# Extra transposes on TensorE in four of its waits in a quantised-linear and expert kernel

## The edit

A helper `stay_busy(into, times)` transposes the identity into the first 128 columns of a PSUM bank, `times` times, without a semaphore. It is called in four places: 40 times ahead of the waits of `c1(0, 0)` (bank 5), 20 times ahead of the wait of `c1(1, 0)` (bank 7), and in `quantised_t` for row 0 of batch 0, after the wait for ScalarE's copy of the factors and before the wait for the first rounded row: 40 times in layer 1 (bank 0) and 28 times in layer 2 (bank 2). What is written is not read; the later work of the same bank overwrites it.

```diff
@@ -745,10 +745,19 @@
+            def stay_busy(into, times):
+
+                for _ in range(times):
+                    transpose(into[:, 0:P], ident[:, :], ident[:, :])
+
             def c1(t, half):
 
                 b, r = t // ROWS, t % ROWS
                 if half == 0:
+                    if t == 0:
+                        stay_busy(bank[5], 40)
+                    elif t == 1:
+                        stay_busy(bank[7], 20)
                     if t == 0:
                         pe.wait_ge(s["ready1"], 1)
                         pe.wait_ge(s["ready3"], 1)
@@ -813,6 +822,8 @@
                 if n == 0:
                     pe.wait_ge(s[f"s_copied{L}"], b + 1)
+                    if b == 0:
+                        stay_busy(bank_of(b, L, 0), (40, 28)[L - 1])
                 pe.wait_ge(s[scaled], ROWS * b + r + 1)
```

## What the kernel has to compute

```python
def _smooth_quant_linear(x, w):
    s = jnp.sqrt(jnp.maximum(amax_x, EPS) / jnp.maximum(amax_w, EPS))   # column maxima
    xs = x / s
    ws = w * s
    x_q = jnp.clip(jnp.round(xs / x_scale), -QMAX, QMAX)                # row scales
    w_q = jnp.clip(jnp.round(ws / w_scale), -QMAX, QMAX)
    return x_q @ w_q.T * x_scale * w_scale.T
x = x + jnp.tanh(g_xattn[0]) * _L0_xattn_ref(_layernorm(x), fside, ctx)
```

```python
x = x + jnp.tanh(g_ffn[0]) * _L0_ffn_ref(_layernorm(x), ...)
```

## The kernel as it stood

| | us |
|---|---|
| three executions | 893.54, 901.99, 902.14 |
| their median | 901.99 |
| the profiled execution | 893.16 |
| its span, first to last instruction | 891.4 |
| around the span | 1.76 |
| TensorE busy in the span | 776.3 |
| VectorE, ScalarE, GpSimd busy | 449.3, 301.4, 526.2 |
| mean granted TensorE clock, 1 is 2.4 GHz | 0.943 |

### One profiled run, no edit

One profiled execution on the slowest core, in us unless ns is written; L12 is line 12 of the kernel. 1 busy time (PEld: TensorE's weight loads), 2 busy tenths in 40 slices (PEclk: granted clock), 3 DMA queues, 4 the chain that ended last, 5 costly groups with the idle time before them and its releaser, 6 DMA issues.

```text
span 891.4 us, 16696 instructions
## 1 busy us (share of the span) xinstructions
PE 776.3 (87%) x4484; PEld 691.3 (78%) x4485; DVE 449.3 (50%) x901; ACT 301.4 (34%) x586; POOL 526.2 (59%) x377
## 2 busy tenths in 40 slices
PE   4558479987797979999999999998899999899992
PEld 3435367766585869999999999997799999789991
DVE  5998688879866543333433343332233333233331
ACT  1537247266433222322332332332232332223220
POOL 1323567485756881240786751776870487878882
PEclk9787779999889999999999999998899999989997
DMA  8355483497123434252465454464553368869999
GB/s 304 104 187 199 154 314 136 169 376 269 62 91 138 177 116 145 74 173 86 141 199 180 148 151 134 148 193 127 163 181 104 116 201 186 179 138 218 220 202 284
DMA packets 68857, 153.53 MB, mean 172 GB/s; under 512 B 6720, under 2 KB 8768, under 8 KB 68832
## 3 DMA queue, kind: packets, MB, share of 16 engines
q0 software_dynamic: 24400, 70.86, 30.2%
q1 hardware_dynamic: 32768, 59.03, 19.5%
q10 hardware_dynamic: 11664, 23.33, 7.2%
HBM read 85.43 MB, written 67.76 MB: 172 GB/s over the span
## 4 chain that ended last, share of the span: by engine, by line
PE 49%; POOL 20%; DVE 15%; issue 6%; ACT 4%; DMA 2%; ACTq 2%; POOLq 1%; SPq 0%; DVEq 0%
PE bank L710 25%; PE bank L727 12%; POOL acc L679 10%; POOL ring_lo L500 4%; PE bank L1150 3%; PE bank L823 2%; PE bank L718 2%; PE bank L735 2%; POOL dispatched L556 2%; ACTq L1309 2%; POOL ring_hi L498 2%; DVE amax L1636 1%; PE bank L841 1%; POOL ring_lo L515 1%; ACT wa L1243 1%
## 5 line engine op out<-in xcount | busy, mean ns | idle before, releaser
L710 PE MATMUL bank<-ring_hi,xr_hi 128*128 x632 | 163.0, 339 | 14.5 <-DVE xr_lo L2082 14.5
L710 PE MATMUL bank<-ring_lo,xr_hi 128*128 x632 | 155.2, 327 | 0.0
L710 PE MATMUL bank<-ring_hi,xr_lo 128*128 x632 | 155.0, 327 | 0.0
L498 POOL CAST ring_hi<-raw 128x1408 fp32r<-128x1408 f32 x34 | 47.0, 1383 | 161.6 <-PE bank L710 146.1
L710 PEld LDWEIGHTS bank<-ring_hi,xr_hi 128*128 128x128 f32 x632 | 110.5, 192 | 22.7 <-issue 16.4
L1206 ACT ACTIVATE ht_hi<-bank 128x384 fp32r<-128x384 f32 x95 | 46.6, 491 | 233.8 <-PE bank L718 229.8
L2091 DVE TENSOR_TENSOR ht_lo<-bank,ht_hi 128x384 fp32r<-128x384 f32 x79 | 44.1, 558 | 154.8 <-ACT ht_hi L1206 154.7
L727 PE MATMUL bank<-ring_hi,ht_hi 112*128 (+3 forms) x285 | 114.8, 403 | 4.0 <-ACT spare L1301 2.7
L679 POOL DMA_INDIRECT acc<-expert_out,out_row x64 | 99.1, 1549 | 23.3 <-issue 23.3
L710 PEld LDWEIGHTS bank<-ring_hi,xr_lo 128*128 128x128 f32 x632 | 112.9, 191 | 0.0
L710 PEld LDWEIGHTS bank<-ring_lo,xr_hi 128*128 128x128 f32 x632 | 112.7, 191 | 0.0
(11 more groups left out here) (229 smaller groups left out, 1278.2 us busy)
## 6 DMA issues: line engine op xcount, KB each, us to landing
raw<-in_L_ffn_w_routed_dram POOLq DMA_DIRECT2D x32, 704.0 KB, 4.8
x_in<-dispatched SPq DMA_DIRECT2D x79, 264.0 KB, 2.9
expert_out<-zero_rows ACTq DMA_DIRECT2D x9, 2304.0 KB, 17.2
expert_out<-y_out SPq DMA_DIRECT2D x79, 256.0 KB, 2.0
raw<-in_L_ffn_w_routed_dram POOLq DMA_DIRECT2D x16, 448.0 KB, 4.2
dispatched<-zero_rows SPq DMA_DIRECT2D x1, 4224.0 KB, 29.8
acc<-in_x_dram SPq DMA_DIRECT2D x4, 1024.0 KB, 11.4
raw<-in_L_ffn_w_routed_dram POOLq DMA_DIRECT2D x16, 256.0 KB, 4.1
```

Source lines behind the costliest of these rows:

```text
L498: g.tensor_copy(hi, raw13[:, :, m, :]).then_inc(s[rounded], 1)
L710: last = mm(outs[m], half[:, c * P:(c + 1) * P], ring13(w, slot_at, c, m), start=(c == 0 and half is x_hi and w is ring13_hi), stop=(c == ...
```

## Timing with the edit

Run time went down by 0.5%.

The kernel after took 891.68 us (median of 20 executions, 888.85 to 899.04), the kernel before on the same chip 899.86 us (20 executions, 892.35 to 902.15). The ratio on record is 0.995, with an interval of 0.9926 to 0.9975: 0.5% of 899.86 is 4.5 us, with ends at 2.2 and 6.7. It isn't the ratio of the two medians, which would be 0.991, but both are within 1% of no change.

A forecast was written before the change was run, and what follows sets the result against it. Bound: first-phase waits in series with TensorE, often at half clock, ahead of a TensorE-full second phase. 1.1 + 0.9 + 0 + 1.4 = 3.4 us off 897.6, halfway between profiled execution and median, gave 894.2 us; range 886 to 901.

The forecast's parts named there:

- Place A: Layer 1 of batch 0, 40 transposes: ScalarE's two pairs of copies end sooner; 1.1 us, ends 0.7 and 1.5.
- a fall after the first is possible: At A, the clock may fall after ScalarE's first pair of copies, so 1.1 us was taken instead of 1.5.
- through the first only: At A, the full clock lasts through ScalarE's first pair of copies only: 0.7 us gained.
- Place B: Layer 2 of batch 0, 28 transposes: first row blocks faster at full clock; 0.9 us, bounded at 0 and 2.5.
- Should move with them: Argument against the gain given back: VectorE's and ScalarE's waits follow from the same ScalarE steps and shift along.
- Place C: Ahead of c1(0, 0), 40 transposes: matmuls up to 2 us sooner, but nothing on the path, 0 us.
- Place D: Ahead of c1(1, 0), 20 transposes: full-clock matmuls bring VectorE's next step sooner; 1.4 us, between 1.1 and 2.8.
- the row of the wait: At D, VectorE's wait of 1.11 us for the result of c1(1, 0), taken as the least gain there.
- no row tells which the next executions take: Executions shown lie on two levels 8.8 us apart; which level the next ones take was held unknown.
- The held clock: Rival: clock stays full through all work behind the bursts; gain 6.8 us, 886.4 or halfway 890.8; chance 0.20.
- The gain given back: Rival: earlier TensorE results meet a waiting VectorE or a ScalarE issuing clearing transfers; all 3.4 us go; chance 0.20.
- The overlong bursts: Rival: the bursts run at half clock and outlast their waits; 4.2 us slower, 897.4 or halfway 901.8; chance 0.07.

The follow-up runs named there:

- kernel with no burst ahead of 314 us: Kernel after without its four bursts, instead 20 transposes at the end of TensorE's first phase, ahead of tile 0: 899.13 us, ratio 1.003.
- the move: VectorE's four steps for the output rows moved ahead of low_rows(0, 0): before with it 893.92 us, after 891.96, after with longer bursts 890.06.
- second trace of after: The kernel after, unchanged, run and profiled once more: 892.23 us, ratio 0.9965; its profiled execution 893.5 us.
- the four kernels of the first set: Kernel after with D alone, all but D, A and B at 60 and 46, D alone at 60: means 892.31, 893.63, 890.65, 893.47 us.
- the first with bursts at more waits: Kernel after with bursts at nine first-phase waits, among them 34 transposes ahead of the tokens of batch 2, layer 2: 892.7 us, ratio 0.9955.

## Review

### Why the prediction was right or wrong

**The time** was near, 894.2 against 891.68, and the sum of 3.4 us lies beside 3.6 us of the profiled executions and the 3.0 to 3.6 us by which each level came down. Both are in part luck. Of the sum's terms only C was right and D right in kind, and a gain that no term held made up for A and B. And no execution of after took the 894.2 that I put halfway between the levels: the nearest took 891.70 and 895.79, and the median lies at the lower ones because 11 of 20 did.

*Place A, 1.1 us: wrong, 0 in the profiled execution.* The step that failed is "a fall after the first is possible": it took for granted that a full clock at the burst's end is still there when the first row blocks come, 2.4 us later. In after 2.32 us stayed open, the clock fell at 32.38, 0.24 us into the first blocks, and they and the second pair ran at 0.50. Filled to its end the wait gave 1.1 us by 42.4 and 1.5 by 50.4, so the size of the gain was right and the count of transposes too small. The four traces with 40 gave 0.0, 0.0, 0.8 and 1.4 us: the 1.4 where only 0.73 us stayed open, the 0.8 where the clock fell behind the first pair, at 34.94, as the 0.7 "through the first only" had it.

*Place B, 0.9 us: wrong, a loss of 0.35 to 1.18 us.* I named the mechanism as a rival, a ScalarE held by the clearing transfers, and gave it 0.20 for the whole gain. It acted at this place alone: the issue was held 1.18 us longer in after, and VectorE waited by as much for weights scaled with ScalarE's next copy. The step that failed is that I looked for the path in ScalarE's row blocks, while VectorE's ran through that copy and GpSimd. "Should move with them" held for the issue's end in the ten traces with 6.15 to 6.19 us and failed in the four with 28 transposes. With 44 and 46 the loss is gone, and nothing is gained. The clock fell again at 66.51, as "I expect the clock to fall again inside it" said.

*Place C, 0: right.* The burst took 5.95 us (6.0 worked out), the clock rose at 107.47 us and fell again at 114.30, ahead of most of the work. VectorE's step of 64 elements took 3.51 us, and its release of `c1(1, 0)` came at 125.66 against 125.44; from 114.0 to 131.6 us the shift stayed at 0.2.

*Place D, 1.4 us: mis-sized, 1.99 us.* The mechanism was right: clock, VectorE's wait gone, nothing late in its place. I went by the row of the wait, 1.11 us, as the nearest; the products behind it counted for 0.9 us more, not 0.3.

*The fall at 195.9 us* was in no term. It made 1.2 of the 3.6 us. The kernel with no burst ahead of 314 us was without it too, so no burst is needed, but every trace with the four bursts was, so I can't call it chance: most likely it follows from being early there, which the gain at D brings. That is argued and not tested. With D's 1.99 and the 0.37 of the first transfers this is nearly the whole of the 3.65; what was lost at A and B (0.6) and gained behind 329 us (0.7) nearly cancel.

*The two levels.* The prediction saw them, and had "no row tells which the next executions take". That was wrong in one way: the rows of VectorE and GpSimd at 320 us told of the race and that it was won by 0.34 us (320.02 against 320.36). With the move, one of before's 12 executions is at the upper level, where 16 of 29 unmoved ones were on the same chip, and both traces of a lost race lose their time in it; so the race makes at least most of the distance between the levels. Their means lie 6.7 us apart (900.52 - 893.87); the race lost cost 4.3 us in the second trace of after, and 5.8 us where the burst ahead of tile 0 came with it. What the rest is stays open, since before was never profiled at its upper level. Also open is why the four kernels of the first set and the first with bursts at more waits stayed at the lower level in all 58 executions, with the race in their lists, and after in 11 of 20: a low run of executions alone doesn't show that the race is gone.

**The rivals.** The held clock did not come: no trace of after held it through A, B and D. The gain given back held at B, and in one trace at the loop's first transfer. The overlong bursts did not come at 40, 28 and 20, since transposes ran at 0.11 us at full clock and lifted it at C; with 60 at D, and with the misplaced 34, bursts at full clock outlasted their waits and cost 0.24 us (with the gain of 2.0 gone) and 2.2 us, and the burst ahead of tile 0 came with the upper level.

### What to carry to other kernels

Fill a wait with idle work up to its release and no further: where 2.0 to 2.5 us were left open here, the clock fell behind the burst in some executions and not in others, and what went past the release delayed the path. Choose only a wait with dense work on the path behind it, and follow the gain to the next thing that doesn't move with it, such as an engine held while it issues transfers. Take several traces: a gain read against one trace of before holds that trace's own slow and quick stretches. Before medians of two levels are compared, look for two engines that meet within a few tenths of a microsecond; by the medians, taking that meeting apart was worth 4.3 us here, and the bursts then 2.0, or 3.9 with the longer ones.

### What was unexpected in the hardware

VectorE's and GpSimd's steps held each other for whole instructions: 3.80 us for 1.34, 3.17 for 0.19 and 4.08 for 3.19. The issue of three transfers on ScalarE took 6.15 to 6.19 us in ten traces and 6.51 to 7.40 us in the four with 28 transposes at B; when it started made no difference. The same burst with the same 2.32 us left open was followed by a fall at 32.38 in one trace and at 34.94 in another, so a single trace can't price one burst. And TensorE with nothing but transposes of the identity kept its full clock, and at C rose to it from 0.50 at 107.47, within a burst of 40 that began at 104.58.
